# Attention and top-2 expert kernel: 39 expert tiles in place of 40

## What was changed

NSLOT becomes 39. 4096 tokens with two experts each are 8192 rows in tiles of 256; with eight experts, of which each can leave at most one tile partly filled, no routing needs more than 39. The loop still covers tiles 4 to 35, in two turns of 16. Four steps stand before it, and three (tiles 36, 37, 38) instead of four behind it. Waits that counted 10 scatters for each of the four buffers now count 10 for the first three and 9 for the last. Tile 38, now the last, uses the other `pD` bank than tile 39 did, so the two residual products that reuse these banks change places.

```diff
-    NSLOT = TOPK * NFULL + E
+    NSLOT = TOPK * NFULL + E - 1
...
                 for j in range(4):
                     step(j, j, 1)
-                with eng.Fori(0, (NSLOT - 8) // AT_ONCE) as q:
+                with eng.Fori(0, (NSLOT - 4) // AT_ONCE) as q:
                     for n in range(AT_ONCE):
                         step(AT_ONCE * q + 4 + n, n % 4, AT_ONCE // 4 * q + 2 + n // 4)
-                for r in range(4):
-                    step(NSLOT - 4 + r, r, NSLOT // 4)
+                done = NSLOT - (NSLOT - 4) % AT_ONCE
+                for j in range(done, NSLOT):
+                    step(j, j % 4, j // 4 + 1)
...
                 tiles(pool, step)
                 for r in range(4):
-                    pool.wait_ge(t_made[r], 32 * (NSLOT // 4))
+                    pool.wait_ge(t_made[r], 32 * ((NSLOT + 3 - r) // 4))
...
             def _(sp):
                 for r in range(4):
-                    sp.wait_ge(t_made[r], 32 * (NSLOT // 4))
+                    sp.wait_ge(t_made[r], 32 * ((NSLOT + 3 - r) // 4))
...
             def _(pe):
-                for n in (7, 0, 1, 2, 3, 4, 5, 6):
+                for n in (7, 0, 1, 2, 3, 4, 6, 5):
+                    if n == 6:
+                        pe.wait_ge(t_y, 2 * (NSLOT - 1))
                     if n == 5:
-                        pe.wait_ge(t_y, 2 * (NSLOT - 1))
-                    if n == 6:
                         pe.wait_ge(t_y, 2 * NSLOT)
                     nc.tensor.matmul(total[n][:], ident[:], y_sb[:, of_block(n), LOG:WIDE], start=True, stop=False)
```

## What the kernel has to compute

```python
def attn(x, Wq, Wk, Wv, Wa, ba, Wo, gamma, beta):          # 8 heads of 64
    xn = layernorm(x) * gamma + beta
    q, k, v = heads(xn @ Wq), heads(xn @ Wk), heads(xn @ Wv)
    alpha = sigmoid(heads(xn @ Wa + ba))
    k = k / maximum(norm(k), 1e-12)
    def step(S, inp):                                       # over the 256 tokens
        S = a_t[..., None] * S + k_t[..., None] * v_t[..., None, :]
        return S, einsum('bhji,bhj->bhi', S, q_t)
    return outs.reshape(B, T, 512) @ Wo + x

def ffn(x, Wr, W1, W2, W3):                                 # 8 experts, 128 -> 512 -> 128
    probs = softmax(x @ Wr.T)
    idx = top_k(probs, 2); w = probs[idx] / sum(probs[idx])
    combine = zeros((T, 8)).at[arange(T)[:, None], idx].set(w)
    hmid = silu(einsum('th,ehf->tef', x, W1)) * einsum('th,ehf->tef', x, W3)
    return einsum('te,tef,efh->th', combine, hmid, W2)

x = layernorm(x + attn(x, ...))
out = layernorm(x + ffn(x, ...))
```

## Baseline

| what | us |
|---|---|
| timed runs, median | 584.75 |
| timed runs, lowest and highest | 580.4, 585.34 |
| the profiled execution, its own time | 587.8 |
| its span | 586.0 |
| PE busy in the span | 509.2 (87%) |
| DVE busy | 364.8 (62%) |
| ACT busy | 256.5 (44%) |
| POOL busy | 205.5 (35%) |

### Its profile

One profiled execution on the slowest core, in us unless ns is written; L12 is line 12 of the kernel. 1 busy time (PEld: TensorE's weight loads), 2 busy tenths in 40 slices (PEclk: granted clock), 3 DMA queues, 4 the chain that ended last, 5 costly groups with the idle time before them and its releaser, 6 DMA issues.

```text
span 586.0 us, 12175 instructions
## 1 busy us (share of the span) xinstructions
PE 509.2 (87%) x4016; PEld 439.9 (75%) x4017; DVE 364.8 (62%) x939; ACT 256.5 (44%) x585; POOL 205.5 (35%) x234
## 2 busy tenths in 40 slices
PE   1578899999999999999985109999999999999984
PEld 0568688888777777788864109999999899999731
DVE  5563786677777787778776604555555455555435
ACT  3353455556576655666743003333333233333217
POOL 5426991000000660037274701333333334333400
PEclk9997899999999999999999557999999999999987
DMA  8901652000000110001011395888888788887096
GB/s 277 381 15 42 229 223 84 2 1 2 1 1 2 39 38 1 2 15 48 15 52 34 114 216 176 273 264 275 278 269 272 246 274 263 273 272 258 28 253 182
DMA packets 49771, 83.34 MB, mean 142 GB/s; under 512 B 5392, under 2 KB 34576, under 8 KB 44592
## 3 DMA queue, kind: packets, MB, share of 16 engines
q1 hardware_dynamic: 43152, 69.99, 37.1%
q0 software_dynamic: 4656, 9.75, 4.8%
q10 hardware_dynamic: 1904, 2.89, 1.5%
HBM read 61.29 MB, written 21.31 MB: 141 GB/s over the span
## 4 chain that ended last, share of the span: by engine, by line
PE 78%; DVE 5%; DMA 4%; ACT 4%; issue 3%; POOL 2%; SPq 2%; DVEq 0%; ACTq 0%; POOLq 0%
PE pD L1482 12%; PE pB L221 9%; PE pO L669 8%; PE pA L221 7%; PE pAT L648 7%; PE pO L679 5%; PE pU L1465 3%; PE pG L1463 3%; PE pU L1463 3%; PE pU L1464 3%; PE pG L1464 3%; PE pG L1465 3%; PE pAT L649 2%; POOL expert_rows L451 2%; ACT fo L1663 2%
## 5 line engine op out<-in xcount | busy, mean ns | idle before, releaser
L451 POOL DMA_INDIRECT expert_rows<-y_sb,slot_i x64 | 69.5, 1086 | 178.6 <-issue 120.7
L1589 POOL DMA_INDIRECT made_rows<-yt,to_i x80 | 77.3, 967 | 140.3 <-DVE yt L1563 127.3
L1545 DVE TENSOR_TENSOR hT<-pU,sg 128x512 f32<-128x512 f32 x80 | 55.2, 691 | 75.8 <-PE pU L1465 72.5
L1515 ACT ACTIVATE sg<-pG 128x512 f32<-128x512 f32 x80 | 47.8, 598 | 122.5 <-PE pG L1465 92.5
L1482 PE MATMUL pD<-w_sb,hT 128*128 x640 | 78.2, 275 | 2.2 <-DVE hT L1545 2.2
L1482 PEld LDWEIGHTS pD<-w_sb,hT 128*128 128x128 f32 x640 | 74.6, 192 | 2.6 <-issue 2.6
L1067 DVE TENSOR_TENSOR am<-pAT,causal 128x768 f32<-128x768 f32 x64 | 60.7, 948 | 17.5 <-PE pAT L649 17.4
L669 PE MATMUL pO<-am,vs 128*64 128x256 f32 (+1 forms) x512 | 55.7, 339 | 2.3 <-DVE am L1067 2.3
L648 PE MATMUL pAT<-qd,kd 64*128 64x256 f32 x256 | 45.9, 432 | 4.4 <-DVE x_sb L1008 2.7
L1463 PE MATMUL pG<-x_hi,wt 128*128 128x256 f32 x160 | 49.2, 307 | 0.0
L1465 PE MATMUL pU<-x_hi,wt 128*128 128x256 f32 x160 | 45.9, 287 | 0.0
(11 more groups left out here) (236 smaller groups left out, 1226.0 us busy)
## 6 DMA issues: line engine op xcount, KB each, us to landing
wt<-expert_parts SPq DMA_DIRECT2D x40, 1024.0 KB
xt<-expert_rows SPq DMA_DIRECT2D x40, 133.0 KB, 2.3
expert_parts<-high SPq DMA_DIRECT2D x16, 256.0 KB, 2.6
expert_parts<-w_lo SPq DMA_DIRECT2D x16, 256.0 KB, 2.4
made<-made_rows SPq DMA_DIRECT2D x16, 256.0 KB, 5.1
x_sb<-in_L_attn_x SPq DMA_DIRECT2D x4, 512.0 KB, 9.8
w_lo<-in_L_ffn_W ACTq DMA_DIRECT2D x1, 2048.0 KB, 14.5
w_lo<-in_L_ffn_W SPq DMA_DIRECT2D x1, 2048.0 KB, 11.0
```

Source lines behind the costliest of these rows:

```text
L451: nc.gpsimd.indirect_dma_start(out=rows_d[:, :], out_offset=bass.IndirectOffsetOnAxis(ap=slot_i[:, k, t:t + 1], axis=0), in_=y_sb[:, t, LO ...
L1545: nc.vector.tensor_tensor(hT[:, r % 2, 2 * a:2 * a + 2, :], pU[a][:], sg[:, a], ALU.mult).then_inc(t_hid, 1)
L1589: nc.gpsimd.indirect_dma_start(out=made_d[:, :], out_offset=bass.IndirectOffsetOnAxis(ap=to_i[:, r, n:n + 1], axis=0), in_=yt[:, r, n, :], ...
```

## A guess before measuring

The prediction took TensorE to bound the expert stage, with one tile step of 4.88 us removed and all else kept: 584.75 - 4.88 = 579.87 us. It expected 579.9 us, between 576.0 and 583.5.

## Timing with the edit

Run time went down by 0.82%.

| | before | after |
|---|---|---|
| median of 16 runs, us | 583.6 | 579.42 |
| lowest and highest | 580.07, 586.83 | 576.08, 581.51 |
| ratio, 95% interval | | 0.9918 [0.9898, 0.9938] |
| the profiled execution: own time, span | 587.8, 586.0 | 581.13, 579.3 |

What follows compares the result with a forecast made beforehand.

Steps and rivals of the forecast that it cites:

- its own 4.88 us: In the chain of tile products: the change takes one step out, minus 4.88 us.
- TensorE sets the pace: In the expert stage: TensorE's busy time equals the stretch, 78.06 of 78.06 us, so its products pace the tiles.
- no other unit can hold a tile back: In the expert stage: transfers take 0.83 and 0.76 of their engines, ACT, DVE and POOL well under two thirds.
- A tile costs the same wherever it stands and whether it holds rows: In the expert stage: each tile's matmul group follows the last by 4.88 us, with the same work with or without rows.
- The cost of the jump is kept: At the loop's one jump back: 32 tiles stay in the loop, so the 2.74 us of issue on DVE stays.
- The way to the other side: At the loop's jump back, exit and head: waits of 2.74 us without slack return 8.2 us, giving 588 us.
- The end: After the last tile's products: yt, scatter, 2.25 us of landing, load and final stage stay as before, despite swapped buffers.
- The forecast's sum: Whole kernel: 584.75 - 4.88 = 579.87 us, about 0.8% less.

## Review

### Why the prediction was right

The forecast was 579.9 us, within 1%; the kernel took 579.42 us, and the ratio was 0.9918 [0.9898, 0.9938]. That the two times lie so close is in part luck. The forecast started from 584.75 us, the median of three runs, and 16 runs gave 583.6; from there its own 4.88 us would have led to 578.7.

**The main cause.** One expert tile less takes one period of 4.88 us out of a chain that TensorE alone paces. Between the `down` products of the first and the last tile the kernel before took 190.83 us and the changed one 186.17, 4.66 less; the other 0.2 us went into a longer stall where the loop jumps back. With only the work on the last tile left out, and the routing table and its arrays still sized for 40 tiles, these were 186.16 us and the ratio 0.9905 [0.9877, 0.9933], so the smaller table has no part in it that shows.

**TensorE sets the pace: right, shown from both sides.** With a quarter of the weight load left out for 35 tiles, the tiles stayed 4.88 us apart and the time at 577.98 us, though the transfers' share of their engines fell from 0.84 to 0.69. With four matmuls a tile left out and all loads kept, the distance fell to 4.40 us and the time to 563.88. The claim that no other unit can hold a tile back is true with little room: at 4.40 us a tile and a transfers' share of 0.90, six tiles were held up at the product that waits for their weights, by 1.6 us in all, and of the 18.2 us that four matmuls a tile are worth only 15.6 came.

**A tile costs the same wherever it stands and whether it holds rows: right.** With the loop's second turn of 16 tiles left out the products span 106.37 us, and the slope is (186.17 - 1.73 - 106.37) / 16 = 4.88 us, where 1.73 us is the stall of the jump that went with them. With this input 36 tiles hold rows, so 13 of these 16 do; the tile that the change takes out holds none. The forecast read one row wrongly. It gave the distance from 542.00 to 546.66 as 4.88 us too, and it is 4.66; the one behind it is 4.13. Both are the shorter distances of the last two tiles, the changed kernel ends in the same two (4.66 and 4.14), and so the tile that goes is still worth a full 4.88.

**Why 39 tiles are enough.** Thirty-two full tiles and one partly filled one for each of eight experts would make 40. But when all eight have a partly filled tile, the 8192 rows leave at most 31 full ones, which makes 39.

**The cost of the jump is kept: right for this change, for an incomplete reason.** The stall of the one jump back cost 1.54 us before and 1.73 us after. The forecast quoted the 2.74 us for which VectorE issued nothing there; TensorE still had matmuls to work on and waited only 1.3 us before and 1.5 after, so the row of an idle engine overstates what the chain pays. Nor is it a price of a jump: in a loop of turns of 8 tiles, with three jumps, first to last products took 184.42 us and no distance was out of line. What costs is the jump over the body of 16 tiles. The way to the other side, more such stalls of 2.74 us each for 588 us, asked for something that further jumps alone do not bring. The stall was also not the same in all kernels with the long body: 1.01 us with a quarter of the weight load left out, where the transfers' share was 0.69, and 2.47 us with four matmuls a tile left out, where it was 0.90. That it grows with the traffic would fit a load of instructions that has to share the transfer engines, but no run varied the traffic at the jump alone. The Trainium skill, "Runtime: NRT & Kernel Launch", section "Instruction fetch mechanics", says that a taken branch whose target lies outside the current two-page window must wait for a DMA of the target page. The traces fit that rule: three packets of instruction loads between 450 and 465 us with the long body, none with the short one. Such packets also moved elsewhere in the long body where no tile was late, so a packet by itself is no stall. That the length of the body, and not where its code happens to lie, decides was not tried.

**The end: right.** From the last tile's products to the end were 35.21 us before and 34.87 after, though the last tile uses the other `pD` bank and the two residual products swap. In both kernels TensorE was done with the residual products and idle for 2.0 us before the first made rows landed. The swap was not undone by itself; the kernel with only the last tile's work left out has it too and took 34.48 us there.

**The spread.** The profiled spans differ by 6.7 us, more than the change is worth. 1.70 us of this lie ahead of the tiles, most of it in the last landing of the row scatter, 7.60 us in one execution and 5.89 in the other. The forecast's sum took the median and not one span, and so was not drawn along.

### What to carry to other kernels

When one engine is busy for all of a stage at a constant clock, expect a whole step taken out to be worth its distance in the chain of waits. Read the distance between the same rows of neighbouring steps, and check whether the steps at the end are shorter and stay. Split two traces at such rows before comparing spans, since drift ahead of the changed stage can be as large as the change. Price a stall by what the chain loses over the neighbouring steps, not by the idle time of the engine that shows it, and try a shorter loop body before taking a stall at a jump as given.

### What the runs showed of the hardware

- A jump back over 16 tiles of instructions cost the chain 1.54 us in the kernel before, 1.73 in the changed one and in the one with the full table, 1.01 with a quarter of the weight load left out and 2.47 with four matmuls a tile left out. Over 8 tiles it cost nothing, in three jumps out of three.
- The start of the tiles differed by 5.0 us between profiled executions of kernels with the same program ahead of it: the first tile's products stood at 355.35 us with a quarter of the weight load left out, 356.82 with 16 tiles fewer, 358.26 in the changed kernel and 360.32 with turns of eight. Most of it is there before the last landing of the row scatter, which began between 335.43 and 340.33 us; the landing itself took from 3.66 us, with only the last tile's work left out, to 7.60 in the kernel before. That is about as wide as the range of the timed runs of one kernel (576.08 to 581.51). With one execution of each, it is not shown that the execution and not the kernel makes the difference.
- Transfers at 0.84 of their engines, with loads of 1024 and 133 KB a tile, left TensorE's 4.88 us untouched. With 0.48 us a tile less to do for TensorE, at 0.90, six tiles were late by 0.05 to 0.5 us each at the product that waits for weights.
